# A routed feed-forward block with ten instead of six batch rows sent ahead of their shared part

**Trace summary.** How to read it: one execution, slowest core, us unless ns; L and a number is a source line. 1 busy time by engine, 2 the same in 40 slices (tenths; PEclk the granted TensorE clock), 3 DMA queues, 4 the chain that set the end, 5 groups by cost and what they waited for, 6 DMA issues and landing times.

```text
span 302.5 us, 6183 instructions
## 1 busy us (share of the span) xinstructions
PE 242.1 (80%) x1891; PEld 184.7 (61%) x1891; DVE 185.1 (61%) x594; ACT 169.0 (56%) x411; POOL 143.9 (48%) x148
## 2 busy tenths in 40 slices
PE   0776959768796399995999718999999999998930
PEld 0355636446465157663767506999999999975720
DVE  4799967899986756559684103556555556543400
ACT  2927798896885741321223328777767666642410
POOL 1000000037775004776787600577777777777570
PEclk9998778999799579999799955999999999999995
DMA  7999000002222001328512366055464644311193
GB/s 237 400 325 397 3 0 3 0 33 107 102 104 89 2 0 37 109 108 274 193 72 107 109 199 231 29 161 161 126 196 143 175 131 124 105 50 54 30 157 47
DMA packets 23806, 37.30 MB, mean 123 GB/s; under 512 B 3648, under 2 KB 15808, under 8 KB 23216
## 3 DMA queue, kind: packets, MB, share of 16 engines
q1 hardware_dynamic: 15264, 22.03, 23.8%
q0 software_dynamic: 8512, 14.89, 16.9%
HBM read 22.03 MB, written 19.20 MB: 136 GB/s over the span
## 4 chain that ended last, share of the span: by engine, by line
PE 34%; issue 19%; POOL 16%; DVE 13%; ACT 11%; DMA 3%; SPq 0%; POOLq 0%; ACTq 0%
POOL table L990 13%; PE bank L446 11%; PE bank L434 6%; PE bank L436 5%; PE bank L435 5%; ACT n L539 4%; PE bank L407 3%; POOL out L1038 3%; ACT rows L553 3%; DVE stats L681 2%; DVE stats L712 2%; ACT w_split L571 2%; DVE h L701 1%; DVE rows L708 1%; DMA rows<-in_x 1%
## 5 line engine op out<-in xcount | busy, mean ns | idle before, releaser
L990 POOL DMA_INDIRECT table<-rows,place x64 | 66.0, 1032 | 88.0 <-DVE place L770 46.5
L1031 POOL DMA_INDIRECT out<-w_full x51 | 49.4, 969 | 34.1 <-DVE w_full L966 19.2
L599 ACT ACTIVATE n1T<-bank,g_scale 128x512 f32<-128x512 f32 x32 | 22.0, 687 | 46.6 <-PE bank L388 40.5
L434 PE MATMUL bank<-xT_hi,w_split 128*128 128x256 f16 (+1 forms) x156 | 41.9, 271 | 0.2
L436 PE MATMUL bank<-xT_hi,w_split 128*128 128x256 f16 (+1 forms) x156 | 41.9, 271 | 0.0
L435 PE MATMUL bank<-xT_lo,w_split 128*128 128x256 f16 (+1 forms) x156 | 41.8, 270 | 0.0
L446 PE MATMUL bank<-w_full,hid 128*128 x284 | 38.5, 277 | 0.1
L446 PEld LDWEIGHTS bank<-w_full,hid 128*128 128x128 f32 x284 | 34.8, 192 | 1.4 <-issue 0.2
L918 DVE SCALAR_TENSOR_TENSOR hid<-bank,h_scale,n1T 128x512 f32<-128x512 f32 x32 | 23.5, 747 | 18.6 <-ACT n1T L599 13.1
L400 PEld LDWEIGHTS bank<-w_full,hid 128*128 128x128 f32 x256 | 31.8, 197 | 2.1 <-issue 0.3
L400 PE MATMUL bank<-w_full,hid 128*128 128x128 f32 x256 | 31.9, 280 | 0.0
(11 more groups left out here) (136 smaller groups left out, 440.9 us busy)
## 6 DMA issues: line engine op xcount, KB each, us to landing
w_full<-table SPq DMA_DIRECT2D x24, 264.0 KB, 3.3
rows<-in_x SPq DMA_DIRECT2D x8, 512.0 KB, 7.6
w_full<-in_weights SPq DMA_DIRECT2D x3, 1152.0 KB, 11.6
table<-in_pads SPq DMA_DIRECT2D x1, 2112.0 KB, 8.6
table<-in_pads SPq DMA_DIRECT2D x8, 264.0 KB
x_ring<-table SPq DMA_DIRECT2D x8, 264.0 KB, 3.2
out<-rows POOLq DMA_DIRECT2D x6, 256.0 KB, 6.7
table<-rows,place POOLq DMA_INDIRECT x64, 2.4
```

Of the source, the lines that this page charges most:

```text
L434: mm(o, w_of(kind, e, 0, c), xT_hi[k][:, 0:w], start=True, stop=False)
L990: g.indirect_dma_start(table[:, :], bass.IndirectOffsetOnAxis(ap=place[:, i:i + 1], axis=0), rows[:, i, :], None).then_inc(done, 16)
L1031: g.indirect_dma_start(out[:, :], bass.IndirectOffsetOnAxis(ap=x_in[k][:, s, 2 * D:2 * D + 1].bitcast(I32), axis=0), x_in[k][:, s, 0:D], N ...
```

**Timings so far.**

| | us |
|---|---|
| median of three runs | 303.39 |
| the profiled execution, its time | 304.56 |
| its span in the trace | 302.5 |
| TensorE busy | 242.1 (80%) |
| VectorE busy | 185.1 (61%) |
| ScalarE busy | 169.0 (56%) |
| GpSimd busy | 143.9 (48%) |
| mean granted TensorE clock | 0.913 of full |

**Task.**

```python
x = x + ssm(layernorm(x))                       # stage one, recurrence h = a*h + B x
n = layernorm(x)
shared_out = swiglu(n, shared_gate, shared_up, shared_down)
logits = n @ gate_w.T
top_id = argmax(logits, axis=-1)
score  = sigmoid(max(logits, axis=-1))
xs = n * score[:, None]
routed_out = sum over e of swiglu(where(top_id == e, xs, 0), r_gate[e], r_up[e], r_down[e])
return x + shared_out + routed_out
```

**Modification.** Ten late blocks, five of them in the middle.

Three constants' worth of schedule move. `LATE` goes from 6 to 10 and `MIDDLE` from 3 to 5. With it `EARLY` goes from 10 to 6, `FIRST` from 13 to 11, and the blocks behind the routed tiles from 3 to 5. `tile_map` moves one block ahead, the two weight splits from blocks 7 and 8 to 3 and 5. `keep_step` has no waits for row tiles 32 and up, whose place is known only after stage one.

```diff
-LATE = 6
-MIDDLE = 3
+LATE = 10
+MIDDLE = 5
...
-                if b == 5:
+                if b == 4:
                     tile_map()
-                if b in (7, 8):
-                    routed_weights_lo(b - 7)
+                if b in (3, 5):
+                    routed_weights_lo((b - 3) // 2)
...
             def keep_step(i):
                 q = GROUP * (i // GT) + 2 * GROUP
                 turn = i % GT
-                if turn == 2:
+                if q < PAIRS and turn == 2:
                     pool.wait_ge(s_y, q + 1)
...
-                if turn == 14:
+                if q < PAIRS and turn == 14:
                     pool.wait_ge(s_bu, min(q + 3, PAIRS))
```

More of the change, by code:

```diff
@@ L1001, in keep_step @@
                 turn = i % GT
-                if turn == 2:
+                if q < PAIRS and turn == 2:
                     pool.wait_ge(s_y, q + 1)
-                if turn == 4:
+                if q < PAIRS and turn == 4:
                     pool.wait_ge(s_t1, 2 * min(q + 2, PAIRS))
-                if turn == 6:
+                if q < PAIRS and turn == 6:
                     pool.wait_ge(s_bu, min(q + 2, PAIRS))
-                if turn == 8:
+                if q < PAIRS and turn == 8:
                     pool.wait_ge(s_t2, 2 * q + 1)
-                if turn == 10:
+                if q < PAIRS and turn == 10:
                     pool.wait_ge(s_y, q + 2)
-                if turn == 12:
+                if q < PAIRS and turn == 12:
                     pool.wait_ge(s_t1, 2 * min(q + 3, PAIRS))
-                if turn == 14:
+                if q < PAIRS and turn == 14:
                     pool.wait_ge(s_bu, min(q + 3, PAIRS))
```

**Effect.** The kernel now needs 2.9% less time.

The changed kernel takes **294.44 us** (median of four runs, 292.25 to 295.15) where the kernel before takes 303.38 (four runs, 302.44 to 303.95). The ratio is 0.9709, with a 95% interval of 0.9658 to 0.976. The forecast was 293.8, in a range of 290.5 to 298.5.

The account below looks back on a forecast made before the run. No engine was busy throughout; GpSimd's scatters held the first tile and its accumulating DMAs set the end. Terms of -15.5, -1.0 and +6.9 summed to -9.6 us, from the median 303.39 to 293.8 us, range 290.5 to 298.5.

Parts of the forecast that it names:

- Step 1: GpSimd's scatters to the table: idle 21 us filled, last scatter at about 150, first tile's data 21.8 us earlier.
- Step 2: VectorE's map and weight splits in the shared stage: moved earlier, priced at nothing; 4.7 us if the cover fails.
- Step 3: Eleven shared blocks ahead of the routed tiles: they, not the scatters, hold the first tile; first scores 15.5 us sooner.
- step 4: TensorE's clock at the start of the routed tiles: a shorter break gives -1.0 us, ends 0 and -3.1.
- step 5: Routed stage: the same 71 result scatters at the same pace, everything moved by -16.5 us.
- step 6: Tail: four more accumulating DMAs and two more blocks side by side; DMAs end last by 0.6 us, costing +6.9 us.
- the clock rival: Start of the routed tiles: TensorE's clock stays up over the short break, 291.7 us; 15 in 100 with cheaper DMAs.
- the DMAs' branch: Tail: ten accumulating DMAs at 1.72 us each, packets through at 287.6 us, setting the end.
- TensorE's branch: Tail: last late_base ends at 282.6 us, its DMA's packets at 287.0, just ahead of the other DMAs' end.
- The rival of serial DMAs: Tail: ten accumulating DMAs cost 2.93 us each one after the other, +3.4 us, 306.8 us; 7 in 100.

Follow-up runs that it names:

- e0: The changed kernel run once more with no edit: 295.01 us, ratio 0.9734 to the kernel before.
- e3: The changed kernel with the map back at block 5 and the weight splits back at blocks 7 and 8: 294.77 us, ratio 0.9728.
- e2: The changed kernel with only six late blocks, as before, but still eleven shared blocks ahead of the tiles: 310.84 us, ratio 1.0241.
- e1: The changed kernel with ten late blocks but thirteen shared blocks ahead of the tiles, as before (MIDDLE 7): 300.34 us, ratio 0.9894.
- e5: The changed kernel with ScalarE's scores and scaling of tiles 0 and 1 ahead of its last two late_base: 290.13 us, ratio 0.955.
- e7: The changed kernel with tile 0 and 1 scores ahead of the last copies and the map in four parts: 284.79 us, ratio 0.9377.
- e4: The changed kernel with one shared block fewer ahead of the tiles and one more behind (MIDDLE 4): 294.36 us, ratio 0.969.
- e6: The changed kernel with the map cut into four parts at blocks 4 to 7, splits at blocks 3 and 8: median 288.42 us, ratio 0.9469.

**Why the prediction was right, point by point.**

The forecast was a sum of three terms on the span. Each is read from both traces of the change:

| step | forecast | first trace | e0 |
|---|---|---|---|
| first scores (steps 1 to 3) | -15.5 | 161.37 - 179.19 = -17.8 | 164.69 - 179.19 = -14.5 |
| first scores to first result scatter (step 4) | -1.0 | 12.3 - 12.6 = -0.3 | 11.4 - 12.6 = -1.2 |
| the 71 result scatters (step 5) | 0 | 90.0 - 90.1 = -0.1 | 90.0 - 90.1 = -0.1 |
| last scatter's end to the end (step 6) | +6.9 | 26.5 - 20.6 = +5.9 | 26.85 - 20.6 = +6.2 |
| sum | -9.6 | -12.3 | -9.6 |

*Step 1* held: the last scatter at 149.9 for a forecast of about 150, the load at 152.9 for 153. That the scatters have time in hand is shown by e3, where the load comes 1.1 us later and the `tanh` does not wait for it, and that they held the first tile before by e2.

*Step 2* held: one stall of 3.5 us, no second one, as laid out; e3 confirms the price of nothing. The cover is thin, though: of the two `hid` behind the second split (141.03 to 142.43), the first ends at about 141.7, and the up matmul that waits for it starts at 142.04.

*Step 3* held in its mechanism. Its size has two parts that I had not seen. The shared stage ran 0.4 us earlier in the first trace from its start (its `places(3)` at 121.01 for 121.40). And the time at half clock behind the map's stall, which I had carried over unchanged, is not a constant: none in the first trace, 3.4 us in e1 and e3, 6.8 in e0, 3.4 before. That is why one trace is 2.3 us better than the forecast here and the other 1.0 worse.

*Step 4*: the clock did fall in the short break, and the first gate matmul ran at half speed (0.42), so the clock rival, with 15 in 100, did not come about. It was at 1.2 GHz from 163.0 to 169.8 in the first trace and from 167.7 to 171.2 in e0, and the size of this term follows it: -0.3 and -1.2 around the forecast of -1.0. In e5 and e7 it stayed at 2.4 GHz there.

*Step 5* held to 0.1 us.

*Step 6* is where a reason was wrong while the number was near. I had the DMAs win over the last shared block by 0.6 us. It was the other way: the last two DMAs waited for ScalarE, and the queue ran short once. Two sizes of the DMAs' branch were at fault. The price of one DMA was 1.72 us in the forecast and 1.63 in e1, by which ten end 0.9 us sooner: what e1 has over the six of before is 6.0 us for four, 1.5 each, since the first ones in the queue are the slow ones. And the first accumulating DMA follows the last scatter's end by 1.94 or 1.95 us in every trace with ten late blocks and by 3.02 in the two with six, a saving of 1.1 us that I can't explain. So the DMAs' branch was some 2 us too long in the sum: 22.2 us from the last scatter's end to the last packets, where e1, in which it sets the end, has 20.3. TensorE's branch was 21.6 in the sum (17.2 to the end of the last copy, then 4.4) and took 21.1 in the first trace (16.9 and 4.2); it is the longer one by about 1. The rival of serial DMAs fell: e1 issued ten within 13.2 us.

That e0 sums up to the forecast to the tenth is luck: step 3 is 1.0 worse there, steps 4, 5 and 6 are 1.0 better together. Against the medians the forecast of -9.6 compares with -8.9 in the first series and -8.5 in e0. Of the 1.1 us between -9.6 and -8.5 in e0, 1.0 is that the profiled execution of the kernel before (304.56) was slower than the median that e0 is set against (303.54).

**What to carry to other kernels.**

Where two chains meet, find out which one is late and by how much before moving either: here shortening the one alone (e2) cost 7 us, the other alone (e1) gave 3, and both gave 8 to 9. Once one engine's work sets the end both in the middle and in the tail, moving its work between them is free (e4), and only its idle gaps are left to win: the 3.5 us behind another engine's long job (e6) and the break at a change of stage, where the next stage's first step stood behind copies that the first tile did not need yet (e5). Such a gap can cost more than its length: in e0 the clock fell within the stall of 3.5 us, and 2.8 us came on top.

**What the runs showed of the hardware that I had not expected.**

The granted clock behind one and the same stall of 3.5 us stayed at 2.4 GHz in one execution and fell to 1.2 GHz in others. Where it fell before the stall had ended (e0, e4), it stayed down for 6.8 us; where it fell 0.3 to 1.2 us after the end (before, e1, e2, e3, e5), for 3.4. The same program took 292.25 us in one of eight executions, and 294.9 to 295.4 in six; the trace of the fast one is the one without that fall. What decides it was not tried.

Ten accumulating DMAs of 256 KB in one queue flow at 1.63 us each in the mean, about 160 GB/s. Once under way they go at 178 to 182 GB/s beside TensorE at work (275 to 280 in the first trace) and at 177 to 181 without it (286 to 292 in e1).
